# Graph attention, then a mixture of experts, on one core: the next window's scans and selections between the groups of this window's sums, the division beside the next expansion

## The chip, the core and the metric

The kernel runs on one core of a Trainium2 chip. A core has TensorE (PE: matrix products, with weight loads shown apart as PEld), VectorE (DVE), ScalarE (ACT), GpSimd (POOL, which issues the indirect gathers and scatters here) and SyncE (SP, which issues the other transfers); 16 DMA engines move the data. Each engine runs its instructions in the order in which they are written and waits on semaphores. The metric is the device time of one launch in microseconds (us), lower is better.

## What is computed

```python
def gat(x, edge_index, W, att_src, att_dst, bias):        # N = 6250 nodes, 8 heads of 32
    h = jnp.einsum('nf,fhd->nhd', x, W)
    a_src = jnp.sum(h * att_src, axis=-1)
    a_dst = jnp.sum(h * att_dst, axis=-1)
    src, dst = edge_index                                  # 206250 edges, sorted by dst
    e = jax.nn.leaky_relu(a_src[src] + a_dst[dst], 0.2)
    e_max = jax.ops.segment_max(e, dst, num_segments=N)
    e_exp = jnp.exp(e - e_max[dst])
    denom = jax.ops.segment_sum(e_exp, dst, num_segments=N)
    alpha = e_exp / (denom[dst] + 1e-16)
    out = jax.ops.segment_sum(h[src] * alpha[:, :, None], dst, num_segments=N)
    return jax.nn.relu(out.reshape(N, -1) + bias)
...
x = x + gat(layernorm(x), edge_index, W, att_src, att_dst, bias)
# 16 experts of 256 -> 512 -> 256, the best 2 of each token by gate, then a layernorm
x = x + moe(layernorm(x))
```

## The kernel before

The program has three parts. `build_graph` projects the layer-normed nodes into a table of rows (256 values of h and 8 of `a_src`) in HBM and makes a plan of windows. `attend` goes over 49 windows, and `experts` runs the mixture. The change is in `attend`, with a few constants in `build_graph`.

**A window** is up to 36 slots of 128 edges of one block of 128 nodes, in three thirds of 12 slots and nine groups of 4. For every slot GpSimd gathers 128 rows of the table (`gather`, L829) into one of two buffers `rows`. Two 0/1 matrices tie edges to nodes: `to_node_b` (bfloat16, made by VectorE in `edges_to_nodes` and widened to f32 by ScalarE in `widen`) and `to_edge` (f32, made by ScalarE in `nodes_to_edges` from a copy of the destinations on all partitions, which SP loads in `load_dst`). In one window:

- `third`, three times: the third's `a_src` values are copied (L908), turned by PE, scanned along the edges to a running maximum (L912), turned back, split into two bfloat16 parts (`end_hi`, `end_lo`) and selected by 24 bfloat16 products (L1170, L1171). Thirds 1 and 2 stand at the window's start, third 0 of the next window behind the logits.
- `tops`: the node's highest logit, and with it `vals` (L945): the node's `a_dst` and its maximum, 16 columns.
- `expand`: 36 f32 products bring `vals` from nodes to edges (L1181). `logits` adds, applies the leaky slope and subtracts the maximum; ScalarE exponentiates.
- `products` weights the rows (L968, nine operations of 4 slots) and `sums` adds them on PE (36 f32 products of 264 columns, L1191), accumulating in one bank.
- VectorE fades the accumulator (L1035), adds the sums (L1039), divides, adds bias and residual (`neg_mean` at L1056), and normalises the row (L1062); ScalarE makes its root in between.
- the router of the window before: `gate_turn`, `gate_score`, `gate_pick`, `gate_rank`, `places`.

What sets the order is the order in which each engine's list is written (`attend_window` of the engine). GpSimd may gather into a third of a buffer once the sums of the window two before have used it:

```python
pool.wait_ge(group_summed, NG * (j - 2) + (i + 1) * (TH // GS))
```

In the last window VectorE finds the slots of the first 29 token blocks (`find_slots`), and GpSimd then scatters these to the experts' queue with 58 indirect transfers (L851).

## Time and profile before

| | |
|---|---|
| median of 3 timed runs | 3648.11 us (3642.22 to 3649.89) |
| the profiled execution | 3652.99 us |
| its span, first to last instruction | 3650.9 us |
| PE, PEld busy | 2599.6 us (71%), 2242.9 us (61%) |
| DVE busy | 1778.2 us (49%) |
| ACT busy | 1398.6 us (38%) |
| POOL busy | 1765.2 us (48%) |
| mean granted clock of TensorE, as a share of full speed | 0.689 |

Busy shares are means over the whole program. The loop of windows and the experts have different limits, so what an edit in a window is worth is read from one window's order of time: which engine waits, and for what. In the rows below a number in brackets is the time for which the engine sat idle before the instruction, and behind the arrow stands what it waited for; "issue" is time in which it waited for nothing that the profile shows. An f32 product shows as two passes, each with its own weight load.

### The profile page before, as it was taken

Reading aid. Unit: us, or ns where it says so; the run is one execution under the profiler, and the core shown is the slowest. Engines: PE = TensorE matmul, PEld = TensorE weight load, DVE = VectorE, ACT = ScalarE, POOL = GpSimd, SP = SyncE. Lnnn points to the kernel's source line nnn. Section 1 sums busy time; section 2 is a strip of 40 time slices with the busy share of each in tenths; the row PEclk is TensorE's granted clock in tenths of the full one; section 3 lists DMA queues with packets and bytes.
Section 4 is the critical chain, followed back from the end, with each engine's and each line's share of the span. In section 5 each row is a group of like instructions: output and inputs, shape, how many; then the busy total and the mean of one; then the engine's idle time right before and its main releaser. Section 6 shows DMA issues by size and latency. Waiting matters only on the chain. (4 is left out here: it accounts for less than half of the span.)

```text
span 3650.9 us, 57429 instructions
## 1 busy us (share of the span) xinstructions
PE 2599.6 (71%) x14985; PEld 2242.9 (61%) x14986; DVE 1778.2 (49%) x5141; ACT 1398.6 (38%) x2753; POOL 1765.2 (48%) x1881
## 2 busy tenths in 40 slices
PE   6477776767676776767676767677776764799892
PEld 4356565656565665656565656556565653799782
DVE  5355554545555545555555555454555543011445
ACT  3243433333333424243333333342433330466673
POOL 0565545454646455554546464545545435500424
PEclk9565656666666656566666666565656665899996
DMA  4554435353534444443435343444434335722645
GB/s 148 169 158 128 147 115 158 104 160 109 159 119 150 132 132 138 126 154 111 156 108 163 119 152 127 139 132 129 147 115 157 107 98 175 282 69 71 188 143 162
DMA packets 227564, 506.96 MB, mean 139 GB/s; under 512 B 42956, under 2 KB 145066, under 8 KB 221086
## 3 DMA queue, kind: packets, MB, share of 16 engines
q0 software_dynamic: 89088, 250.06, 23.8%
q1 hardware_dynamic: 102192, 218.22, 17.3%
q10 hardware_dynamic: 36236, 38.13, 3.0%
q8 instruction: 19, 0.31, 0.0%
q14 instruction: 29, 0.24, 0.0%
HBM read 420.44 MB, written 87.46 MB: 139 GB/s over the span
## 5 line engine op out<-in xcount | busy, mean ns | idle before, releaser
L829 POOL DMA_INDIRECT arena<-table,idx x1639 | 1552.9, 947 | 1294.5 <-PE bank L1191 796.1
L1191 PE MATMUL bank<-arena 128*128 128x264 f32 x3528 | 900.7, 422 | 2.7 <-issue 2.5
L1181 PE MATMUL pair<-vals,arena 128*128 128x16 f32 x3528 | 761.3, 375 | 128.7 <-DVE drop L947 116.1
L1181 PEld LDWEIGHTS pair<-vals,arena 128*128 128x128 f32 x3528 | 756.3, 333 | 132.8 <-issue 127.9
L1191 PEld LDWEIGHTS bank<-arena 128*128 128x128 f32 x3528 | 741.9, 212 | 144.4 <-issue 2.5
L968 DVE TENSOR_TENSOR arena<-arena,bank 128x1024 f32<-128x1024 f32 x441 | 502.9, 1215 | 1.3 <-ACT arena L1125 1.3
L1082 ACT COPY yT<-bank 128x256 f32<-128x256 f32 x49 | 18.2, 372 | 1253.3 <-PE bank L1197 1253.3
L1162 PE MATMUL bank<-ident,a_src 128*96 128x128 f32 x147 | 65.9, 448 | 489.9 <-DVE a_src L908 489.9
L1162 PEld LDWEIGHTS bank<-ident,a_src 128*96 128x96 f32 x147 | 22.9, 156 | 534.6 <-DVE a_src L908 534.6
L1105 ACT ACTIVATE apart<-arena 128x512 f32<-128x512 int32 x441 | 312.3, 719 | 60.5 <-DMA arena<-dst_pad 17.2
L1113 ACT ACTIVATE arena<-apart,one 128x512 f32<-128x512 f32 x441 | 307.3, 707 | 0.0
L893 DVE TENSOR_TENSOR to_node_b<-arena,bank 128x512 bf16<-128x512 f32 x441 | 268.0, 681 | 14.2 <-DVE starts L877 14.2
L1490 POOL DMA_INDIRECT taken<-queue_out,slot x98 | 99.9, 1019 | 359.4 <-DVEq L1601 212.7
L953 DVE TENSOR_TENSOR logit<-arena,pair 128x288 f32<-128x288 f32 x49 | 22.2, 454 | 453.1 <-PE pair L1181 453.1
L1701 PE MATMUL bank<-xT,w_now 128*128 128x128 f32 x1824 | 231.2, 282 | 14.5 <-ACT xT L1638 14.5
L1094 ACT CAST arena<-to_node_b 128x512 f32<-128x512 bf16 x441 | 233.2, 612 | 0.0
L1131 ACT ACTIVATE square<-xy_out,neg_mean 128x256 f32<-128x256 f32 x49 | 24.9, 508 | 540.4 <-DVE neg_mean L1056 540.4
L1701 PEld LDWEIGHTS bank<-xT,w_now 128*128 128x128 f32 x1824 | 219.5, 197 | 16.8 <-ACT xT L1638 15.0
L1711 PE MATMUL bank<-arena,hT 128*128 x912 | 218.7, 384 | 4.6 <-DVE rows_out L1558 4.6
L1558 DVE TENSOR_TENSOR rows_out<-bank,b_b 128x256 f32<-128x256 f32 x114 | 48.4, 425 | 352.6 <-DMA queue_out<-rows_out 324.4
L1170 PE MATMUL bank<-end_hi,to_node_b 128*128 128x9 bf16 x1764 | 114.1, 171 | 138.9 <-DVE end_lo L923 138.9
L1170 PEld LDWEIGHTS bank<-end_hi,to_node_b 128*128 128x128 bf16 x1764 | 101.8, 104 | 173.8 <-DVE end_lo L923 165.0
(262 smaller groups left out, 2858.6 us busy)
## 6 DMA issues: line engine op xcount, KB each, us to landing
arena<-dst_pad SPq DMA_DIRECT2D x49, 2304.0 KB
arena<-table,idx POOLq DMA_INDIRECT x1639, 2.8
queue_in<-zeros SPq DMA_DIRECT2D x49, 384.0 KB, 4.5
arena<-in_L_ffn_w_dram ACTq DMA_DIRECT2D x32, 512.0 KB, 11.2
rows_in<-queue_in SPq DMA_DIRECT2D x114, 128.0 KB
queue_out<-rows_out ACTq DMA_DIRECT2D x114, 128.0 KB
queue_out<-zeros SPq DMA_DIRECT2D x49, 256.0 KB, 4.4
xy<-xy_out SPq DMA_DIRECT2D x49, 256.0 KB
```

What stands on the lines that cost most here:

```text
L829: nc.gpsimd.indirect_dma_start(rows[p][:, s, :], None, table[:, :], bass.IndirectOffsetOnAxis(ap=idx[:, p, s:s + 1], axis=0)).then_inc(row ...
L893: nc.vector.tensor_tensor(to_node_b[p][:, s, :], iota_n.unsqueeze(1).to_broadcast([P, GS, P]), ps_prep[p][:, 1, s].unsqueeze(2).to_broadca ...
L968: nc.vector.tensor_tensor(r, r, prob[:, s, :].unsqueeze(3).to_broadcast([P, GS, H, HD]), ALU.mult).then_inc(weighted, 1)
L1094: nc.scalar.copy(to_node[:, s, :], to_node_b[p][:, s, :]).then_inc(to_node_ready, 1)
L1105: nc.scalar.activation(apart[:, i % 2, :], dst_b[:, i * GS * P:(i + 1) * GS * P], ACT.Abs, bias=column(nbase, j)).then_inc(apart_ready, 1)
L1113: nc.scalar.activation(to_edge[:, i * GS:(i + 1) * GS, :].rearrange("p s e -> p (s e)"), apart[:, i % 2, :], ACT.Relu, bias=one[:, 0:1], s ...
L1170: nc.tensor.matmul(o, to_node_b[p][:, i * TH + q, :], end_hi[:, q, :], start=True, stop=False)
L1181: done = nc.tensor.matmul(ps_exp[:, s // (W // 2), s % (W // 2), :], to_edge[:, s, :], vals[:], start=True, stop=True)
L1191: done = nc.tensor.matmul(ps_sum, to_node[:, s, :], rows[p][:, s, :], start=(s == 0), stop=(s == W - 1))
L1490: nc.gpsimd.indirect_dma_start(taken[:, b % RING, c, :], None, queue_out[0:(LEAST_0 + NB * CLEAR_OUT) * P, :], bass.IndirectOffsetOnAxis(a ...
L1701: last = nc.tensor.matmul(ps_up[1 - p][:, f * P:(f + 1) * P], w1_now[:, 1 - p, c, f * P:(f + 1) * P], xT[:, 1 - p, c, :], start=(c == 0), ...
L1711: last = nc.tensor.matmul(ps_down[p][:, 0:D], hT[:, p, c, :], w2_sb[:, bass.ds(e, 1), c, :].rearrange("p o d -> p (o d)"), start=(c == 0), ...
```

## The change

- **Parts.** `vals` becomes three bfloat16 parts of the f32 values (`adst_parts`, split once at the end of `build_graph`; the maximum in two parts, and `top` is their sum), `to_edge` becomes bfloat16 and has two buffers, and `expand` runs three products a slot that add up in PSUM, 108 in all. `starts`, `node` and the constant `rep` become bfloat16 for `turn_ends`, which also makes the three `wall` products that `third` made before.
- **Order.** `third` is cut into `third_take`, `third_scan` and `third_ends` on VectorE, `third_turn`, `third_back` and `select` on PE. All three thirds and `tops` of window j + 1 now run in window j: the first between `expand` and the sums, the other two between the groups of sums, with `edges_to_nodes` of window j + 2 in three pieces of 12 slots. The post chain is cut into `fade_sums`, `add_sums` and `normalise`; the latter two of window j - 1 run at the start of window j.
- **SP and ScalarE.** The ends of the edges are loaded two windows earlier, and `load_dst` stands first in a window. ScalarE makes `spread` (the root) of the window before ahead of the exponentials, and `nodes_to_edges` in two pieces.
- **Last window.** `find_slots` moves from before the window's thirds to behind its products, the router of the window before and PE's last group.

```diff
-                    for q in range(GS):
-                        s = i * GS + q
-                        done = nc.tensor.matmul(ps_exp[:, s // (W // 2), s % (W // 2), :], to_edge[:, s, :], vals[:], start=True, stop=True)
+                    for s in range(i * GS, (i + 1) * GS):
+                        for q in range(PARTS):
+                            done = nc.tensor.matmul(ps_exp[:, s // (W // 2), s % (W // 2), :], to_edge[:, p, s, :], vals[:, q, :],
+                                                    start=(q == 0), stop=(q == PARTS - 1))
...
             def load(j, p, k, final):
                 if not final:
-                    sp.wait_ge(ends_read, j + 1)
-                    load_ends(j + 2, p)
+                    sp.wait_ge(to_edge_ready, NG * (j + 1))
+                    nc.sync.sem_inc(sp_went, 1)
+                    load_dst(j + 1)
+                    sp.wait_ge(ends_read, j + 3)
+                    load_ends(j + 4, p)
...
+                own.do(nc.vector.tensor_tensor(top_now[:], peak[:], old[:], ALU.max))
+                own.settle()
+                own.do(nc.vector.tensor_copy(vals[:, 0, H:2 * H], top_now[:]))
+                own.settle()
+                nc.vector.tensor_tensor(vals[:, 1, H:2 * H], top_now[:], vals[:, 0, H:2 * H], ALU.subtract).then_inc(vals_ready, 1)
```

VectorE's list for a window, as it is written now:

```diff
+                if later:
+                    add_sums(j - 1, q, k_last)
+                if not final:
+                    third_take(j + 1, q, k_next, 0)
+                    read_ends(j + 2, p, k + 1)
+                logits(j, p)
+                if not final:
+                    third_scan(j + 1, q, 0)
+                    take(j + 2, p)
+                    third_ends(j + 1, q, 0)
+                if later:
+                    normalise(j - 1, q)
+                for i in range(5):
+                    product(j, p, i)
...
+                product(j, p, 8)
+                if not final:
+                    edges_to_nodes(j + 2, p, 1)
+                if later:
+                    gate_pick(j - 1)
+                if not final:
+                    third_scan(j + 1, q, 2)
...
+                if not final:
+                    third_ends(j + 1, q, 2)
+                    edges_to_nodes(j + 2, p, 2)
+                fade_sums(j)
+                if not final:
+                    tops(j + 1, q, b_next)
+                if later:
+                    gate_rank(j - 1, b_last)
```

Three places show how it moves the lists.

VectorE before, window 1, from the ends of the next window's first third (L917 to L923) on; L968 is a product, L974 the start of the router:

```order
L917 TENSOR_TENSOR end_f<-bank,ends_at 128x96
L919 CAST end_hi<-ends_at 128x12
L921 CAST end_hi<-end_f 128x12x8
L923 TENSOR_TENSOR end_lo<-end_f,end_hi 128x12x8
L968 TENSOR_TENSOR arena<-arena,bank 128x4x256 x9
L974 TENSOR_TENSOR score<-bank,gate_bb 128x16
L976 COPY rank_now<-score 128x2
L977 MAX best<-score 128x8
L979 TENSOR_TENSOR gap<-best 128x1
```

VectorE with the change, the same window, from the scaled row on; L1006 is a product, L922 a piece of `to_node_b`, L940 the scan of a third, L949 to L954 its ends, L931 the read of the plan before the last third's copy:

```order
L1096 TENSOR_SCALAR xy_out<-xy_out,neg_mean,rstd 128x256
L1006 TENSOR_TENSOR arena<-arena,bank 128x4x256 x5
L933 COPY a_src<-arena 128x96
L922 TENSOR_TENSOR to_node_b<-arena,bank 128x1536
L940 SCALAR_TENSOR_TENSOR so_far<-wall,bank 96x128
L1006 TENSOR_TENSOR arena<-arena,bank 128x4x256 x2
L949 TENSOR_TENSOR end_f<-bank,end_hi 128x96
L952 CAST end_hi<-end_f 128x12x8
L954 TENSOR_TENSOR end_lo<-end_f,end_hi 128x12x8
L1006 TENSOR_TENSOR arena<-arena,bank 128x4x256
L931 TENSOR_LOAD plan
L931 ISA x2
```

The nine products no longer stand in a row: pieces of the next window's thirds and of the matrix after that stand between them, and the router follows later.

PE before, window 1, from the router's score to its ranks; L1191 are the sums:

```order
L1203 MATMUL bank<-gate_sb,yT 128x16 x2
L1191 MATMUL bank<-arena 128x264 x36
L713 TENSOR_LOAD plan
L713 ISA x2
L1209 MATMUL bank<-both,upper 128x16
L1210 ISA
L1210 MATMUL bank<-chosen,ones_b 128x16
```

PE with the change, the same window, from the first sums (L1298) on; L1304 turns the row of the window before, L1267 and L1271 turn the `a_src` of a third and its scan:

```order
L1298 MATMUL bank<-arena 128x264 x8
L1304 MATMUL bank<-ident,xy_out 128x128 x2
L1298 MATMUL bank<-arena 128x264 x4
L1267 MATMUL bank<-ident,a_src 96x128
L1298 MATMUL bank<-arena 128x264 x4
L1271 MATMUL bank<-ident,so_far 128x96
L1298 MATMUL bank<-arena 128x264 x4
```

The 36 sums are cut into groups, and behind the third, the fourth and later groups PE stands before a wait on VectorE's copy or scan of the next window.

VectorE before, at the start of the last window; L1246 to L1258 begin the slots of the first part:

```order
L713 ISA
L713 TENSOR_LOAD plan
L713 ISA x3
L713 TENSOR_LOAD plan
L713 ISA x2
L1246 COPY part_length<-bank 128x16
L1248 TENSOR_SCALAR part_blocks_i<-part_length 128x16
L1250 TENSOR_SCALAR part_blocks_i<-part_blocks_i 128x16
L1252 CAST part_blocks_f<-part_blocks_i 128x16
```

VectorE with the change, in the last window; L1050 to L1054 are the ranks of the window before, L1376 and L1378 begin the slots:

```order
L1050 ISA junk,rank_now<-bank,pick_now 128x16
L1050 ISA rank_now 128x1
L1050 ISA junk,rank_now<-bank,pick_now 128x16
L1050 ISA rank_now 128x1
L1052 ISA
L1052 TENSOR_TENSOR chosen<-chosen,both 128x16
L88 REGISTER_ALU
L1054 REGISTER_ALU
L1054 COPY rank<-rank_now 128x2
L88 REGISTER_ALU
L1376 COPY part_length<-bank 128x16
L1378 TENSOR_SCALAR part_blocks_i<-part_length 128x16
```

The slots no longer open the last window: the window's products, fading and the router's ranks stand ahead of them.

## Rows read from the trace of the kernel before

**Rows 1.** Groups by line, gathers: busy us, mean ns | idle before, releasers

```profile
L829 POOL DMA_INDIRECT arena<-table,idx x1639 | 1552.9, 947 | 1294.5 <-PE bank L1191 796.1 <-issue 488.2 <-DVE idx L884 10.3
```

**Rows 2.** One line, last operation of `vals`: ns min/median/max, first and last start

```profile
L945 DVE TENSOR_TENSOR vals<-peak,old x49: 166/166/168, 166.1 to 3012.7; 128x8 f32<-128x8 f32 x49
```

**Rows 3.** Timeline of one window: start us, duration us, line, operation [idle before]

```profile
1582.25 0.23 DVE L908 COPY a_src<-arena 128x96 f32<-128x96 f32 x1 [1.06 <-issue]
...
1588.31 15.54 PE L1181 MATMUL pair<-vals,arena 128*128 128x16 f32 x72 [2.63 <-DVE drop L947]
...
1589.46 5.47 DVE L893 TENSOR_TENSOR to_node_b<-arena,bank 128x512 bf16<-128x512 f32 x9 [0.33 <-DVE starts L877]
...
1605.35 0.31 DVE L961 TENSOR_SCALAR logit<-logit 128x288 f32<-128x288 f32 x1
...
1605.35 1.28 ACT L1122 ACT_TABLE_LOAD   x1
...
1607.71 0.26 DVE L917 TENSOR_TENSOR end_f<-bank,ends_at 128x96 f32<-128x96 f32 x1 [0.52 <-PE bank L1164]
...
1608.43 10.26 DVE L968 TENSOR_TENSOR arena<-arena,bank 128x1024 f32<-128x1024 f32 x9
...
1610.09 17.65 PE L1191 MATMUL bank<-arena 128*128 128x264 f32 x72
...
1617.85 0.95 POOL L829 DMA_INDIRECT arena<-table,idx  x1 [15.41 <-PE bank L1191]
...
1618.61 0.17 DVE L974 TENSOR_TENSOR score<-bank,gate_bb 128x16 f32<-128x16 f32 x1
...
1621.24 0.42 DVE L1035 TENSOR_TENSOR acc<-acc,fade 128x256 f32<-128x256 f32 x1
...
1627.78 0.43 DVE L1039 TENSOR_TENSOR acc<-acc,bank 128x264 f32<-128x264 f32 x1 [6.05 <-PE bank L1191]
...
1630.70 0.15 DVE L1056 TENSOR_SCALAR neg_mean<-total 128x1 f32<-128x1 f32 x1
...
1634.84 0.29 DVE L902 COPY wall<-bank 96x128 f32<-96x128 f32 x1 [1.03 <-issue]
...
1644.30 0.20 DVE L932 TENSOR_SCALAR none<-bank 128x36 f32<-128x36 f32 x1 [0.90 <-issue]
...
1646.89 15.54 PE L1181 MATMUL pair<-vals,arena 128*128 128x16 f32 x72 [2.63 <-DVE drop L947]
```

**Rows 4.** Timeline: first and last product of the selection of a third

```profile
1608.57 0.19 PE L1170 MATMUL bank<-end_hi,to_node_b 128*128 128x9 bf16 x1 [0.90 <-DVE end_lo L923]
...
1609.21 0.17 PE L1171 MATMUL bank<-end_lo,to_node_b 128*128 128x9 bf16 x1
```

**Rows 5.** One line, the gathers: first and last start, time to landing

```profile
L829 POOL DMA_INDIRECT arena<-table,idx x1639: 940/946/1152, 117.7 to 2953.9; - x183
DMA to landing us min/median/max: 2.7/2.8/9.6
```

**Rows 6.** Timeline, end of the attention: last slots, last scatter, first expert operation

```profile
3001.31 0.19 DVE L1268 CAST slot<-part_slot_f 128x58 int32<-128x58 f32 x1
...
3074.47 0.97 POOL L851 DMA_INDIRECT queue_in<-y_ring,slot  x1 [0.30 <-DMA queue_in<-y_ring,slot]
...
3086.31 0.09 DVE L1497 MEMSET row_x<- 128x32 f32 x1 [23.64 <-PEq L569]
```

**Rows 7.** By stretch: busy of PE, PEld, DVE, ACT, POOL; granted clock; DMA share

```profile
1600.00:1604.00 4.00, 4.00 (x21) 3.96 (x21) 0.12 (x1) 0.00 (x0) 1.89 (x2) 0.50 0.36 104
...
1612.00:1614.00 2.00, 2.00 (x8) 1.64 (x7) 2.00 (x2) 1.75 (x4) 0.00 (x0) 0.78 0.00 0
...
1614.00:1618.00 4.00, 4.00 (x19) 3.43 (x18) 4.00 (x5) 3.75 (x6) 0.15 (x1) 1.00 0.00 0
```

**Rows 8.** Timeline, first window: a gather and the products beside it

```profile
186.51 0.96 POOL L829 DMA_INDIRECT arena<-table,idx  x1 [0.30 <-issue]
186.57 10.26 DVE L968 TENSOR_TENSOR arena<-arena,bank 128x1024 f32<-128x1024 f32 x9
```

More of the change, by code:

```diff
@@ L48 @@
 MOST_LOGIT = 1.0
+PARTS = 3
 X = 16
@@ L789, in _ @@
             load_dst(0)
+            for p in range(2):
+                sp.wait_ge(ends_read, p + 1)
+                load_ends(2 + p, p)
             sp.wait_ge(zeros_made, 1)
-            sp.wait_ge(filled, 8)
+            sp.wait_ge(filled, FILLED)
             windows(sp, load)
@@ L802, in _ @@
             nc.sync.sem_inc(sp_went, 1)
+            for p in range(2):
+                sp.wait_ge(ends_loaded[p], 32 * (half + 2))
+                nc.sync.sem_inc(sp_went, 1)
             for b in range(PART):
@@ L1067, in attend_window @@
                     nc.vector.sem_inc(part_steps, 1)
             read_ends(0, 0, 0)
-            take_idx(0, 0)
+            take(0, 0)
             read_ends(1, 1, 0)
-            take_idx(1, 1)
+            for i in range(NT):
+                edges_to_nodes(0, 0, i)
             dve.wait_ge(consts, 48)
-            edges_to_nodes(0, 0)
-            third(0, 0, 0, 0)
+            take(1, 1)
+            for i in range(NT):
+                edges_to_nodes(1, 1, i)
+            for i in range(NT):
+                third_take(0, 0, 0, i)
+                third_scan(0, 0, i)
+                third_ends(0, 0, i)
@@ L1076, in _ @@
+            tops(0, 0, block_of(dve, 0))
             windows(nc.vector, attend_window)
@@ L1155, in third @@
-            def third(j, p, i):
+                nc.tensor.transpose(ps_prep[:, 0, :], src_f[:], ident[0:W, 0:W])
+                nc.tensor.matmul(ps_prep[:, 1, :], node[:], ident_b[:], start=True, stop=True)
+                nc.tensor.matmul(ps_prep[:, 2, :], starts[:, 1:P + 1], ident_b[:], start=True, stop=True)
+                for i in range(NT):
+                    done = nc.tensor.matmul(ps_wall[:, i * P:(i + 1) * P], rep_b[:, i, :], starts[:, 0:P], start=True, stop=True)
+                done.then_inc(ends_turned, 1)
@@ L1212, in attend_window @@
             def attend_window(j, p, k, final):
+                q = 1 - p
                 later = not (isinstance(j, int) and j == 0)
+                expand(j, p)
+                if not final:
+                    third_turn(j + 1, 0)
+                    turn_ends(j + 2, p)
+                    third_back(j + 1, 0)
+                    select(j + 1, q, 0)
+                after(pe, sum_taken, j)
+                sums(j, p, 0)
+                sums(j, p, 1)
+                if later:
+                    gate_turn(j - 1, q)
+                sums(j, p, 2)
+                if not final:
+                    third_turn(j + 1, 1)
+                sums(j, p, 3)
+                if not final:
+                    third_back(j + 1, 1)
+                sums(j, p, 4)
+                if not final:
+                    select(j + 1, q, 1)
+                if later:
+                    gate_score(j - 1)
+                sums(j, p, 5)
+                if not final:
+                    third_turn(j + 1, 2)
+                sums(j, p, 6)
+                if not final:
+                    third_back(j + 1, 2)
+                sums(j, p, 7)
+                if later:
+                    places(j - 1)
+                if not final:
+                    select(j + 1, q, 2)
+                sums(j, p, 8)
                 if final:
@@ L1216, in attend_window @@
                     nc.tensor.matmul(ps_part, ones_b[:], chosen[:, 0, :], start=True, stop=True).then_inc(part_lengths, 1)
-                third(j, p, 1)
-                third(j, p, 2)
-                expand(j)
-                if not final:
-                    turn_ends(j + 2, p)
-                if later:
-                    gate_turn(j - 1, 1 - p)
-                if not final:
-                    third(j + 1, 1 - p, 0)
-                if later:
-                    gate_score(j - 1)
-                sums(j, p)
-                if later:
-                    places(j - 1)
-                if final:
                     gate_turn(j, p)
@@ L1237, in _ @@
             turn_ends(1, 1)
-            third(0, 0, 0)
+            for i in range(NT):
+                third_turn(0, i)
+                third_back(0, i)
+                select(0, 0, i)
             windows(nc.tensor, attend_window)
```

318 lines of the change are left out of this document (178 added, 140 removed).

## The prediction, made before the change was run

> **What bounds the kernel now.** I read the groups by line first, for what GpSimd does and waits for [rows 1]; then the first and last start of an operation that runs once a window, for the length of a window [rows 2]; then the timeline of one window, to see which waits end last [rows 3]; then the program's end. GpSimd issues 1639 gathers, 947 ns each and 0.30 between, (1552.9 + 488.2) / 49 = 41.65 us a window, and then waits some 17 us, 796.1 / 46, until the first sums release a buffer [rows 1]. The operation that runs once a window is the one that makes `vals`, from which the expansion starts; I call its end V. It starts 49 times, from 166.1 to 3012.7 [rows 2], so a window lasts (3012.7 - 166.1) / 48 = 59.30 us, and the attention loop takes 2847 us of the 3651. In the window that starts at 1588.31 [rows 3] the time is one chain, end to end: expansion 15.54; logits to 1605.66, 1.81; the first third of the next window to 1608.43, 2.77; a product before the first sum, 1.66; sums 17.65; from sums to the scaled row, 1627.78 to 1633.81 (the next start less its idle 1.03), 6.03; two reads of the plan 1.03; two thirds to 1644.30, 9.46; peaks to the next expansion 2.59. These make 58.5, and the next expansion starts 58.58 after this one. No engine is full in it: PE runs two of the pieces, VectorE the rest, and GpSimd sits idle for 15.41 before 1617.85 [rows 3].
>
> **What the change takes from that chain.** (a) *Expansion.* 36 f32 products of 16 columns, 72 passes in the trace, become 108 in bfloat16. The trace has no stream of that length; the nearest is a selection, 24 bfloat16 products with as many weight loads, one every (1609.21 - 1608.57) / 23 = 28 ns [rows 4]. 108 of these are 3.0 us. From above, the cost of an f32 pass today, 15.54 / 72 = 0.216, makes 23.3. I take 3.0, the row that has this type and shape of weights. The Trainium skill (TensorE: Matmul & The Clock Gate, section "Wait — 56ns, not 53.3ns?") gives about 62 ns for each small matmul as the bound where hardware decoding is off; by that figure, an estimate, the expansion takes 6.7 and the new chain below 39.2, and no run here shows it. (b) *Division.* The post chain leaves the gap between sums and expansion: peaks are made before the last group of sums is done, and the division runs on VectorE while PE expands. (c) *Two thirds* leave it too, as pieces between products and sums.
>
> **The new chain, counted from V.** VectorE first does two short adds and the ranks of the window before, about 1.1 (eight operations like those of 0.15 to 0.2 in [rows 3]), and reads the plan twice, 1.03 or, with the loop's branch, more: 2.5. Add and divide, 1627.78 to 1630.85, 3.07: 5.6. Copying `a_src` and reading ends: today the latter lies in the 1.15 between 1588.31 and 1589.46; I take 1.0 for both: 6.6. PE's expansion ends at 3.2, so this hides it unless it takes over 6.4. Logits 1.81: 8.4. Then scan, wider copies, ends of the first third, and scaling: today's 2.77, less one PE turn (0.6), plus 0.3 and 0.6: 11.4. ScalarE's square root and exponentials, with two table loads of 1.28 [rows 3] and some 2 us of short activations behind the 5.6, end near 10.2 and stay hidden. A product is 10.26 / 9 = 1.14, so sums start at 12.6.
>
> From 11.4 VectorE has nine products (10.26); the selection matrix of the window after next in three pieces (5.47, today hidden behind the expansion, now in the chain); two thirds (copy 0.23, scan some 0.5, and 0.72 from 1607.71 to 1608.43: 1.45 each); a plan read before the third copy (1.06 idle at 1582.25); routing 2.63 (1618.61 to 1621.24); fading 0.6; and a wait of some 1.5 for PE's first turn, which stands behind three groups of sums [rows 3]. 24.4 in all: 35.8. Peaks with two more small operations, 3.0: the next V at **38.8**. On PE, 17.65 of sums from 12.6, two more selections of 0.8 with a stall each, the turns and the router's small products, together 5.3, put the last selection's end near 35.5; 2.6 of peaks then make 38.1. So both engines reach the next V together, and 20.5 us leave the chain.
>
> **What is late next.** GpSimd. A buffer comes free a third at a time with the sums; the copy for the last third, at 26.4 in the new window, needs the last gather of the next window. With a chain of 38.8 and 41.65 of gathers GpSimd never waits: sums 0 to 2 are done near 20, before it ends the window it is at. The window becomes 41.65, and the copy waits about 3 us. Behind it stand, in VectorE's order, the last product, two pieces of the matrix, routing and peaks; PE stands before its turn and the last three groups. SP's queue is moved too: ends are loaded two windows ahead, and the wide copy of destinations comes first in SP's window, 2304 KB once ScalarE has read the copy before, in the second half of a window and so beside the last gathers. A gather lands 2.8 after its issue in the median and 9.6 at most [rows 5]. That can hold up a third copy by 6.8 in single windows; GpSimd goes on issuing meanwhile, so V shifts and the 41.65 stay. I take **42.2** a window: 41.65, and 0.55 for windows in which one has to wait for the other.
>
> **Start and end.** Before the first window a few small operations and the split constants come in, some 3 us. At the end the change costs. The slots of the first part of tokens are found today at the start of the last window, at 3001.31 + 0.19 = 3001.5, which is 11.4 before the last V (3012.9), and 58 scatters follow until 3075.4, 73.9 us beside the last window [rows 6]. The change puts the slots behind the last products, the ranks of the window before and all sums: products end near V + 20.5, the eighth group of sums near V + 27.6, ranks and the ninth by V + 29.7, the slots themselves take 4.8: V + 34.5. So the scatters end 45.9 later after V than today, with 10.9 more to the first expert operation (3086.31) as now [rows 6].
>
> **The sum.** The profiled execution took 3652.99, 4.9 over the median of the three timed runs. New last V: 166.2 + 3 + 48 x 42.2 = 2195; today's is 3012.9: 818 saved; 46 given back: 772. 3653 - 772 = 2881, less the 4.9 to the median: 2876, said as **2880**. What follows 3086.31 stays as it is. At the bare 41.65 it is 2854.
>
> **Rivals.**
> 1. *The chain is longer than I count.* Then VectorE and PE set the window, and each 1 us over 42.2 is 48 us. Waits that a sum of durations does not hold (PE's turns behind groups, 0.05 to 0.1 at each of dozens of hand-overs) make 43 to 47 likely: 2918 to 3110. For it: the margin is only 3 us. Against it: the pieces are measured ones, with their hand-overs in them. Chance 0.31.
> 2. *PE's clock stays low in the sums.* Today it is at 0.50 (1.2 GHz) through the expansion, although PE is busy all of it, and is at 1.00 (2.4 GHz) from some 3 us into the sums on [rows 7]. The 14.7 us from 1613 to 1627.7 would double: chain 38.8 + 14.7 = 53.5, time 2880 + 48 x 11.3 = 3420. Against it: in the new order PE is still busy for most of the 23 us from its first group to its last. The Trainium skill (TensorE: Matmul & The Clock Gate, Part 1) calls the low state the default that activity releases; by that rule sums cut apart by waits could stay in it, and the trace agrees so far that a sum starts low after PE's waits. Chance 0.07.
> 3. *Bfloat16 buys nothing:* a pass costs 0.216 as in f32, the expansion 23.3, logits start at 23.6 and not at 6.6, the window is 55.8 and the time 3530. This is the case in which the change doesn't do what it says. The selection's 28 ns speaks against it. Chance 0.05.
> 4. *Slower: gathers slow down beside VectorE.* Today GpSimd idles through nearly all products; now it issues beside all of them. The first gather starts at 117.7 [rows 5]; with 3 for the start and 15 from the last gather to V, the time is even when the last V comes 45.9 earlier than now, at (3012.9 - 45.9 - 15 - 120.7) / 1639 = 1.73 a gather. At 1.8 the time is 3767. Against it: in the first window gathers and products do run together, and a gather there takes 0.96 with 0.30 before it, as elsewhere [rows 8]. Chance 0.03. The Trainium skill (SBUF — State Buffer, the box on "DVE blocks DMA") says that a VectorE operation in a two-port mode keeps GpSimd from writing descriptors; by that rule the gathers could stretch, and the first window's rows show no such stall.
>
> **How the numbers follow.** GpSimd-bound near 42: 0.53, 2850 to 2915. Rival 1: 0.31, up to 3110. These hold 0.84, and the range is 2850 to 3120; rivals 2 to 4 lie above it. A measurement of this kernel can tell about 0.2%, 7 us, from no change: faster 0.96, same 0.01 (between rivals 3 and 4), slower 0.03.
>
> **What would show it.** Right: GpSimd's idle before gathers falls from 1294 us to little more than the 488 between issues, and its 17 us waits on sums vanish; V to V is 42 to 43; 108 products expand in 3 to 4 us; logits no longer wait for the expansion; the copy for a window's last third waits for a gather's DMA; scatters begin after the last sums and end some 46 later after the last V. Wrong: a window of 45 with GpSimd still idle (rival 1, and VectorE's waits tell where), sums of 30 us with the clock at 0.50, an expansion over 10 us, or gathers far over 1.25 apart.

## The result, and the profile after the change

| | before | after |
|---|---|---|
| median of 4 timed runs | 3646.77 us | 2911.62 us (2908.53 to 2915.22) |
| ratio, 95% interval | | 0.7985 (0.7971 to 0.7999) |
| the profiled execution, its span | 3652.99, 3650.9 us | 2908.53, 2906.7 us |
| mean granted clock of TensorE | 0.689 | 0.783 |

The forecast was 2880 us with a range of 2850 to 3120: the sign, the mechanism and the range held, and the time is 32 us over the forecast.

The page of after, busy time of the engines and their share of the span:

```profile
PE 1888.9 (65%) x16605; PEld 1551.4 (53%) x16606; DVE 1759.1 (61%) x4758; ACT 1404.1 (48%) x2753; POOL 1768.1 (61%) x1883
```

Only PE does much less work than before (2599.6 us then); the same work of VectorE and GpSimd stands in a shorter span.

Groups by line of after (busy us, mean ns | idle before, what ended it). L852 are the gathers, L1298 the sums, L1290 the expansion, L992 the first operation of the logits, L933 the copies of `a_src`, L1071 the addition of the sums:

```profile
L852 POOL DMA_INDIRECT arena<-table,idx x1639 | 1555.3, 949 | 539.1 <-issue 484.3 <-PE bank L1298 41.0 <-DVE idx L913 13.8
L1298 PE MATMUL bank<-arena 128*128 128x264 f32 x3528 | 1022.7, 446 | 59.5 <-issue 59.0 <-DVE arena L1006 0.4
L1290 PE MATMUL pair<-vals,arena 128*128 128x16 bf16 x5292 | 143.8, 171 | 110.1 <-DVE vals L981 110.1
...
L933 DVE COPY a_src<-arena 128x96 f32<-128x96 f32 x147 | 32.0, 218 | 236.1 <-DMA arena<-table,idx 234.2
...
L992 DVE TENSOR_TENSOR logit<-arena,pair 128x288 f32<-128x288 f32 x49 | 22.2, 454 | 7.4 <-DVE starts L901 7.1 <-issue 0.2
...
L1071 DVE TENSOR_TENSOR acc<-acc,bank 128x264 f32<-128x264 f32 x49 | 21.0, 429 | 146.6 <-issue 146.6
```

The row of L852 answers [rows 1]: GpSimd waited 796.1 us for sums before, 41.0 now, so it issues gathers almost without a break. The row of L992 says that logits no longer wait for the expansion. The row of L933 is the new wait: 234.2 us for gathers that have not landed, 4.9 a window.

One line of after, the last operation of `vals` (count, ns, first and last start), which answers [rows 2]:

```profile
L981 DVE TENSOR_TENSOR vals<-top_now,vals x49: 166/166/226, 165.4 to 2220.7; 128x8 bf16<-128x8 f32 x49
```

A window lasts (2220.7 - 165.4) / 48 = 42.82 us, against 59.30.

The timeline of after through one window and the begin of the next (start us, duration us, engine, line, operation, [idle before]), answering [rows 3]:

```profile
1495.74 0.17 DVE L981 TENSOR_TENSOR vals<-top_now,vals 128x8 bf16<-128x8 f32 x1
...
1498.44 0.43 DVE L1071 TENSOR_TENSOR acc<-acc,bank 128x264 f32<-128x264 f32 x1 [1.49 <-issue]
...
1502.12 0.45 DVE L992 TENSOR_TENSOR logit<-arena,pair 128x288 f32<-128x288 f32 x1 [0.16 <-DVE starts L901]
...
1506.34 5.74 DVE L1006 TENSOR_TENSOR arena<-arena,bank 128x1024 f32<-128x1024 f32 x5
...
1507.65 6.79 PE L1298 MATMUL bank<-arena 128*128 128x264 f32 x16 [1.08 <-issue]
...
1521.09 0.95 POOL L852 DMA_INDIRECT arena<-table,idx  x1 [0.30 <-issue]
...
1521.34 0.35 SPq L771 DMA_DIRECT2D arena<-dst_pad  x1
...
1529.36 0.21 DVE L933 COPY a_src<-arena 128x96 f32<-128x96 f32 x1 [8.01 <-DMA arena<-table,idx]
...
1541.55 0.17 DVE L981 TENSOR_TENSOR vals<-top_now,vals 128x8 bf16<-128x8 f32 x1
...
1541.95 2.89 PE L1290 MATMUL pair<-vals,arena 128*128 128x16 bf16 x108 [2.79 <-DVE vals L981]
...
1547.54 0.43 DVE L1071 TENSOR_TENSOR acc<-acc,bank 128x264 f32<-128x264 f32 x1 [4.79 <-issue]
```

The expansion takes 2.89 us, 26.8 ns a product. V is at 1495.91, logits start 6.2 later, products 10.4, sums 11.7, and the copy for the last third 33.4 later, where it ends an idle time of 8.01. Counting through GpSimd's list, the last gather that this copy needs is the one that starts at 1521.09; it landed by 1529.36, 8.3 later, and between the two, at 1521.34, SP issued the wide load of the destinations (2304 KB).

The windows come in two kinds, in turn, as the loop writes two. In the second of a pair, above, add starts 2.5 after V; in the first of a pair, behind the loop's branch, 5.8 after (1547.54 - 1541.72), with 4.79 of "issue". The window before the one shown, of the first kind, lasted 41.84 (V 1454.07 to 1495.91) and the one shown 45.81.

The end of after, one line each: the slots of the first part, the 58 scatters, the first operation of the experts (first and last start):

```profile
L1398 DVE CAST slot<-part_slot_f x1: 193/193/193, 2256.3 to 2256.3; 128x58 int32<-128x58 f32 x1
L874 POOL DMA_INDIRECT queue_in<-y_ring,slot x58: 967/972/1017, 2256.8 to 2329.5; - x58
L1627 DVE MEMSET row_x<- x1: 85/85/85, 2341.4 to 2341.4; 128x32 f32 x1
```

### The profile page after: what moved, and what is told of

Same layout as the page of the kernel before. It is cut to its first block and busy times, and to the rows that moved or that the text cites. A ratio compares the mean times of both kernels' runs of the same rounds, so it can differ in the third digit from the quotient of the medians.

```text
span 2906.7 us, 60657 instructions
## 1 busy us (share of the span) xinstructions
PE 1888.9 (65%) x16605; PEld 1551.4 (53%) x16606; DVE 1759.1 (61%) x4758; ACT 1404.1 (48%) x2753; POOL 1768.1 (61%) x1883
## 5 line engine op out<-in xcount | busy, mean ns | idle before, releaser
L852 POOL DMA_INDIRECT arena<-table,idx x1639 | 1555.3, 949 | 539.1 <-issue 484.3
L1298 PE MATMUL bank<-arena 128*128 128x264 f32 x3528 | 1022.7, 446 | 59.5 <-issue 59.0
L1298 PEld LDWEIGHTS bank<-arena 128*128 128x128 f32 x3528 | 752.3, 223 | 210.6 <-issue 62.1
L1006 DVE TENSOR_TENSOR arena<-arena,bank 128x1024 f32<-128x1024 f32 x441 | 513.7, 1209 | 9.0 <-DVE end_lo L954 4.7
L1210 ACT ACTIVATE arena<-apart,one 128x512 bf16<-128x512 f32 x441 | 302.5, 706 | 0.0
L1191 ACT CAST arena<-to_node_b 128x512 f32<-128x512 bf16 x441 | 240.5, 615 | 120.4 <-PE bank L1298 109.7
L1267 PE MATMUL bank<-ident,a_src 128*96 128x128 f32 x147 | 52.7, 358 | 372.6 <-DVE a_src L933 372.6
L922 DVE TENSOR_TENSOR to_node_b<-arena,bank 128x1536 bf16<-128x1536 f32 x150 | 262.0, 1749 | 12.3 <-DVE end_lo L954 9.9
L1764 ACT COPY w_now<-arena 128x1024 f32 x114 | 119.2, 1045 | 230.4 <-issue 112.1
L1267 PEld LDWEIGHTS bank<-ident,a_src 128*96 128x96 f32 x147 | 20.7, 140 | 390.3 <-issue 331.5
L1290 PE MATMUL pair<-vals,arena 128*128 128x16 bf16 x5292 | 143.8, 171 | 110.1 <-DVE vals L981 110.1
L1290 PEld LDWEIGHTS pair<-vals,arena 128*128 128x128 bf16 x5292 | 139.4, 99 | 129.9 <-issue 125.6
L1841 PEld LDWEIGHTS bank<-arena,hT 128*128 128x128 f32 x912 | 166.8, 193 | 23.4 <-issue 5.1
L933 DVE COPY a_src<-arena 128x96 f32<-128x96 f32 x147 | 32.0, 218 | 236.1 <-DMA arena<-table,idx 234.2
```

The lines of the kernel that those rows point to most:

```text
L852: nc.gpsimd.indirect_dma_start(rows[p][:, s, :], None, table[:, :], bass.IndirectOffsetOnAxis(ap=idx[:, p, s:s + 1], axis=0)).then_inc(row ...
L922: nc.vector.tensor_tensor(to_node_b[p][:, s, :], iota_n.unsqueeze(1).to_broadcast([P, TH, P]), ps_prep[:, 1, s].unsqueeze(2).to_broadcast( ...
L1006: nc.vector.tensor_tensor(r, r, prob[:, s, :].unsqueeze(3).to_broadcast([P, GS, H, HD]), ALU.mult).then_inc(weighted, 1)
L1191: nc.scalar.copy(to_node[:, s, :], to_node_b[p][:, s, :]).then_inc(to_node_ready, 1)
L1210: nc.scalar.activation(to_edge[:, p, i * GS:(i + 1) * GS, :].rearrange("p s e -> p (s e)"), apart[:, i % 2, :], ACT.Relu, bias=one[:, 0:1] ...
L1290: done = nc.tensor.matmul(ps_exp[:, s // (W // 2), s % (W // 2), :], to_edge[:, p, s, :], vals[:, q, :], start=(q == 0), stop=(q == PARTS ...
```

## What the prediction left open

Most of what lies over the forecast is in the window's length: (42.82 - 42.2) x 48 = 30. GpSimd's own work is (1555.3 + 484.3) / 49 = 41.62 a window, and its 41.0 of waits for sums make 0.85 more. Of the 13.8 for indices 11.1 stand before the first gather, ahead of all windows. My theory after reading the two traces: the load of the destinations makes the last gathers of a window land late, V shifts, and because only two buffers exist, GpSimd then waits for the sums of the shifted window. Its rivals: the chain of VectorE and PE is the bound after all (rival 1 of the prediction), or the uneven windows come from the loop's branch and the late landings cost nothing. Two more questions go with it: which part of the gain is bfloat16's and which the order's, and whether the 46 us given back at the end have to be.

## Experiments

### Fewer gathers

The kernel leaves out every second gather of a window's first two thirds:

```diff
                 def fetch(s):
+                    if s < 2 * TH and s % 2 and not (isinstance(j, int) and j < 2):
+                        return
...
-                    dve.wait_ge(rows_gathered[p][i], 16 * TH * (k + 1))
+                    dve.wait_ge(rows_gathered[p][i], 16 * TH + 8 * TH * k)
```

> The changed kernel with every second gather of the first two thirds left out from window 2 on (the rows of two windows before stay in their place, so the result is another one): GpSimd has 21.4 gathers, 26.8 us, a window. Theory 1 (gathers set the pace): the windows fall to the chain alone, (40.7 + 37.4) / 2 = 39.0 us, total near 2912 - 48 x 3.8 = 2730 us. Theory 2 (the chain sets the pace already and the waits for gathers are incidental): 42.8 a window, 2912 us. If the chain that I counted was too short, windows lie between.

Measured: 2742.62 us (one run). The gathers' group, and three starts of the last operation of `vals` in the timeline:

```profile
L854 POOL DMA_INDIRECT arena<-table,idx x1075 | 1027.2, 956 | 886.6 <-PE bank L1300 573.1 <-issue 302.2 <-DVE idx L915 11.4
```

```profile
1075.67 0.17 DVE L983 TENSOR_TENSOR vals<-top_now,vals 128x8 bf16<-128x8 f32 x1
...
1113.36 0.17 DVE L983 TENSOR_TENSOR vals<-top_now,vals 128x8 bf16<-128x8 f32 x1
...
1154.22 0.17 DVE L983 TENSOR_TENSOR vals<-top_now,vals 128x8 bf16<-128x8 f32 x1
```

GpSimd now waits 573.1 us for sums, and the windows are the chain's own: 37.7 and 40.9 in turn, 39.3 on average of the two. Theory 1 holds: the chain alone is below 41.65, gathers set the pace in the changed kernel, and rival 1 falls. The 3.2 between the two kinds agree with the 3.3 more of "issue" behind the loop's branch.

### The load of the destinations later

SP waits until the third copy of the window has been made:

```diff
                     sp.wait_ge(to_edge_ready, NG * (j + 1))
                     nc.sync.sem_inc(sp_went, 1)
+                    sp.wait_ge(a_src_ready, NT * (j + 1))
+                    nc.sync.sem_inc(sp_went, 1)
                     load_dst(j + 1)
```

> The changed kernel with the 2304 KB load of the destinations issued only after the window's third copy of a_src, so that it no longer runs beside the last gathers of that window. Theory 1 (this load makes the last gather land 5 to 9 us after its start in half of the windows, and the shift makes GpSimd wait for sums in the next one): the copy's waits fall from 234 to some 60 us, every last gather lands 2.8 after its start, window 41.7 to 42.1, total 2865 to 2885 us. Theory 2 (the uneven windows come from the loop's branch, and the late landings cost nothing in the mean): 2912 us. Against it: the load now ends near V, and ScalarE needs it at V + 10; if it is late, more than 2912.

Measured: 2875.34 us (2873.27 to 2879.39), ratio to before 0.7884 (0.7871 to 0.7898), 36 us under the changed kernel. Its groups of gathers and copies:

```profile
L854 POOL DMA_INDIRECT arena<-table,idx x1639 | 1552.8, 947 | 510.0 <-issue 490.4 <-DVE idx L915 11.1 <-PE bank L1300 8.5
...
L935 DVE COPY a_src<-arena 128x96 f32<-128x96 f32 x147 | 31.1, 212 | 228.6 <-DMA arena<-table,idx 226.7
```

One of its windows, the last gather, the copy that needs it and the load:

```profile
1503.03 0.95 POOL L854 DMA_INDIRECT arena<-table,idx  x1 [0.30 <-issue]
...
1505.76 0.21 DVE L935 COPY a_src<-arena 128x96 f32<-128x96 f32 x1 [5.68 <-DMA arena<-table,idx]
...
1506.87 0.35 SPq L771 DMA_DIRECT2D arena<-dst_pad  x1
```

The last gather lands within 2.7 of its start, the load follows the copy, GpSimd's waits for sums fall from 41.0 to 8.5, and a window lasts 42.12 (166.8 to 2188.5), the first two, in which nothing is ahead yet, among them. Theory 1 holds in time and place. The trace of after shows the same without an edit. Of its third copies behind the first window 33 wait for their last gather. In the ten in which the load is issued 1.1 us or more after that gather's start, the copy follows 2.8 to 2.9 us after the start; in the 23 in which it is issued earlier, 4.3 to 8.9 us after. One of its numbers was wrong: the copies still wait 226.7 us in all, not 60. They wait less for the landing and as much more for the gather itself, since V comes earlier while GpSimd cannot go faster; that wait costs nothing.

### A shorter tail behind the third copy

VectorE makes the last product and the other two pieces of the selection matrix ahead of the third copy, and PE the seventh group of sums ahead of its turn:

```diff
                 product(j, p, 7)
-                if not final:
-                    third_take(j + 1, q, k_next, 2)
                 product(j, p, 8)
                 if not final:
                     edges_to_nodes(j + 2, p, 1)
+                    edges_to_nodes(j + 2, p, 2)
+                    third_take(j + 1, q, k_next, 2)
...
-                if not final:
-                    third_turn(j + 1, 2)
                 sums(j, p, 6)
                 if not final:
-                    third_back(j + 1, 2)
+                    third_turn(j + 1, 2)
                 sums(j, p, 7)
+                if not final:
+                    third_back(j + 1, 2)
```

> The changed kernel with the third copy of a_src moved behind the last product and the two later pieces of the selection matrix on VectorE, and PE's turn for it behind the seventh group of sums. Theory 1 (windows lose 1.2 us to GpSimd because V comes late after a late gather): the tail from the copy to V falls from 12.4 to some 8.5, the copy's waits by some 4 us in every second window, GpSimd no longer waits for sums, window 41.8 to 42.1, 2865 to 2885 us. Theory 2 (the tail is a chain of hand-overs in which the moved pieces were cover): the tail stays above 11 and the windows without a wait become longer: 2912 us or more.

Measured: 2879.47 us (2874.05 to 2880.22), ratio 0.7879 (0.7866 to 0.7893). Its gathers:

```profile
L852 POOL DMA_INDIRECT arena<-table,idx x1639 | 1557.2, 950 | 510.4 <-issue 491.7 <-DVE idx L913 12.3 <-PE bank L1297 6.4
```

This run leaves the load where it is and shortens what stands behind the copy (from the copy to V 9.3 in the window whose copy is at 1514.90, against 12.4 in the window shown above). GpSimd's waits for sums fall in the same way, to 6.4, and the window is 42.22 (167.3 to 2194.0). So a late landing costs only where the time from the copy to the next sums has no slack; either cure takes it away, and both come out within 0.6 us a window of GpSimd's own 41.65.

### How long may the expansion be

Three runs lengthen the expansion in the new order, and one takes the parts without the order. The first runs each of the 108 products five times:

```diff
-                        for q in range(PARTS):
+                        for q in [q for r in range(5) for q in range(PARTS)]:
```

> The changed kernel with each of the 108 products of the expansion run five times over (540 products, same values at the end), so that the expansion is as long as the f32 one was, 540 x 27 ns = 14.5 us, in the new order. Theory 1 (gathers set the pace, and the chain has room only in every second window, where the third copy waits some 8 us for a gather): in windows that follow the loop's branch logits start at V + 9.8 today and at V + 15 then, 5.1 later with no room; in the others they start 8.7 later, mostly taken up by the wait: 2.5 to 4.5 a window, 3030 to 3130 us. Theory 2 (the chain sets every window): 6.9 a window, 3240 us. Theory 3 (the order alone makes the gain, the type of the expansion is hidden): 2912 us, as now.

Measured: 3247.8 us (one run), near the number of theory 2, but the trace shows two kinds of windows. PE's expansion in one behind the loop's branch (five pieces), and in the next:

```profile
357.65 0.56 PE L1290 MATMUL pair<-vals,arena 128*128 128x16 bf16 x16 [4.69 <-issue]
360.91 3.54 PE L1290 MATMUL pair<-vals,arena 128*128 128x16 bf16 x127 [2.71 <-issue]
364.85 6.92 PE L1290 MATMUL pair<-vals,arena 128*128 128x16 bf16 x254 [0.40 <-issue]
372.44 3.54 PE L1290 MATMUL pair<-vals,arena 128*128 128x16 bf16 x127 [0.67 <-issue]
377.62 0.57 PE L1290 MATMUL pair<-vals,arena 128*128 128x16 bf16 x16 [1.65 <-issue]
...
409.38 14.88 PE L1290 MATMUL pair<-vals,arena 128*128 128x16 bf16 x540 [2.44 <-DVE vals L981]
```

Behind the branch PE stops four times inside the stream (2.71 + 0.40 + 0.67 + 1.65 = 5.4) and starts late; in the next window the same 540 run through. The length of the expansion is the same in both, so the stops do not come from it; that PE waits there for the added code is argued and not shown. The Trainium skill (Runtime: NRT & Kernel Launch, section "Instruction fetch mechanics") says that a taken branch breaks the sequential prefetch of instructions; the trace agrees in so far as long stops stand behind the branch alone (from the fifth window on 3.7 to 7.0 us in each of these windows, 0 to 0.6 in each of the others). As a test of the order this run was ill made, so the next two lengthen the expansion with few instructions:

```diff
                 after(pe, logits_ready, 2 * j)
+                for i in range(32):
+                    nc.tensor.matmul(pair[:, 288:416], ident[:], iota_n, start=True, stop=True)
```

> The changed kernel with 32 f32 products of 128 columns, of the identity and a constant into columns of PSUM that nothing reads, ahead of the 108 of the expansion: 10 to 17 us of PE's time between V and the logits, as the f32 expansion took, with 32 instructions in place of the 432 of the run with products repeated, whose code PE had to wait for behind the loop's branch. Theory 1 (the order has room for 6 to 9 us of expansion, and beyond it every us shows): logits start at about V + 15 in place of V + 6.2 and V + 9.8; windows 46.0 and 45.5 on a chain of 37.7 and 40.9, GpSimd waits for sums in all of them; about 2912 + 48 x 3.0 = 3055 us. Theory 2 (the waits for code were not what made that run slow): 49.7 a window, 3250 us. Theory 3 (the expansion's length is hidden in the new order): 2912 us.

Measured: 2889.45 us (one run), less than the changed kernel itself and outside all three expectations; theory 3 is nearest. Its expansion, and its groups of sums and copies:

```profile
1522.24 8.88 PE L1287 MATMUL pair<-arena,ident 128*128 128x128 f32 x64 [2.51 <-DVE vals L981]
1530.96 2.87 PE L1292 MATMUL pair<-vals,arena 128*128 128x16 bf16 x108
```

```profile
L1300 PE MATMUL bank<-arena 128*128 128x264 f32 x3528 | 965.0, 427 | 57.3 <-issue 56.9 <-DVE arena L1006 0.4
...
L933 DVE COPY a_src<-arena 128x96 f32<-128x96 f32 x147 | 32.8, 223 | 98.3 <-DMA arena<-table,idx 96.3
```

An expansion of 11.7 us costs nothing here. Two things can pay for it. The granted clock is 0.876 in the mean, and a sum takes 427 ns in place of 446. And the load of the destinations, which follows ScalarE's matrices, comes later: in the window shown at 1510.00, behind the copy at 1509.92, where in the window of after it stood 8.0 ahead of the copy; the copies' waits fall from 234.2 to 96.3. GpSimd's waits for sums are 14.9 us. Which of the two brings how much was not separated. With 46 products in place of 32:

> As the run with 32 f32 products ahead of the expansion, with 46: by that run's 8.88 us for 32, 12.8 + 2.9 = 15.7 us from V to the last product, which is what the f32 expansion took. It gives the order's share without the parts. Theory 1 (beyond some 10 to 12 us every us of expansion is in the chain): logits start 4 us later than with 32, where undisturbed windows took 40.8 in both kinds, so 44.8 a window, GpSimd waits for sums in all, about 2889 + 48 x (44.8 - 42.3) = 3010 us. Theory 2 (the higher clock that the longer work brings the sums goes on paying for it): under 2930 us.

Measured: 3002.33 us (3000.43 to 3004.23), ratio 0.8215 (0.8193 to 0.8237); its logits and its gathers:

```profile
L992 DVE TENSOR_TENSOR logit<-arena,pair 128x288 f32<-128x288 f32 x49 | 22.3, 454 | 300.8 <-PE pair L1292 300.8
```

```profile
L852 POOL DMA_INDIRECT arena<-table,idx x1639 | 1556.7, 950 | 615.0 <-issue 470.4 <-PE bank L1300 123.5 <-DVE idx L913 21.1
```

Theory 1 holds: a window is 44.52 (166.4 to 2303.3), logits wait 6 us a window for PE and GpSimd waits for sums again. This is the order with an expansion as long as the f32 one: 644 us under the 3646.77 of before. The parts without the order are the kernel before with three bfloat16 products a slot in place of the f32 one (and the operations that split the maximum):

```diff
-                        done = nc.tensor.matmul(ps_exp[:, s // (W // 2), s % (W // 2), :], to_edge[:, s, :], vals[:], start=True, stop=True)
+                        for r in range(PARTS):
+                            done = nc.tensor.matmul(ps_exp[:, s // (W // 2), s % (W // 2), :], to_edge[:, s, :], vals[:, r, :],
+                                                    start=(r == 0), stop=(r == PARTS - 1))
```

> The kernel before with the three bfloat16 parts in the expansion and nothing else of the change. Theory 1: the expansion falls from 15.5 to 2.9 us, but VectorE's reads and selection matrix behind V, 6.9 us, which it hid, now set the logits: 8.6 saved, 0.6 lost to the operations that split the maximum, 8.0 a window: window 51.3, 3647 - 48 x 8.0 = 3263 us; GpSimd still waits some 9 us a window for the sums. Theory 2 (all of the shorter expansion shows): 12 a window, 3070 us. Theory 3 (parts buy nothing without the order): 3647 us.

Measured: 3341.45 us (one run), 305 under the same 3646.77; a window is 52.85 (165.0 to 2701.6). One window of it:

```profile
1482.45 3.04 PE L1202 MATMUL pair<-vals,arena 128*128 128x16 bf16 x108 [3.16 <-DVE vals L963]
...
1483.51 5.47 DVE L907 TENSOR_TENSOR to_node_b<-arena,bank 128x512 bf16<-128x512 f32 x9 [0.25 <-DVE starts L891]
1488.90 0.44 DVE L973 TENSOR_TENSOR logit<-arena,pair 128x288 f32<-128x288 f32 x1
...
1495.26 18.69 PE L1213 MATMUL bank<-arena 128*128 128x264 f32 x72
```

Theory 1 names the right piece, the selection matrix that the long expansion hid and that now sets the logits, but it counted 1.5 us a window too much. The sums took 18.69 here and 17.65 in [rows 3], which is 1.0 of it; the rest was not found. Order with the stand-in 644, parts alone 305, both 735: by this the parts are worth 91 us in the new order, since what they shorten is mostly hidden there. The 91 is not exact, because no run has the f32 expansion itself in the new order. The products that stand in for it raise the mean clock to 0.885. In the run with the products repeated, the windows without the long stops took 46.2 us in the mean, with 14.88 of expansion; by these, an estimate, the parts are worth 48 x (46.2 - 42.8) = 163 us.

### The end

The slots at the start of the last window (VectorE, and PE's product for their counts ahead of the expansion):

```diff
+                if final:
+                    nc.vector.sem_inc(part_steps, 1)
+                    dve.wait_ge(part_lengths, 1)
+                    find_slots(nc, Steps(dve, part_steps, 2), ps_part, 0.0, pick, rank, 0, PART, slot=slot, **part
+                               ).then_inc(part_slots, 1)
                 if later:
                     add_sums(j - 1, q, k_last)
```

> The changed kernel with the slots of the first part found at the start of the last window, as before the change, ahead of everything else there. Theory 1 (the end of attention is the 58 scatters, which begin when the slots are there): slots at V + 6.3 in place of V + 35.6, 29 us less: 2880 to 2885 us. Theory 2 (the last window itself, or the rows that the scatters send, is as late): less than 10 us.

Measured: 2882.59 us (2880.91 to 2885.53), ratio 0.7891 (0.7878 to 0.7905): 29 less, as theory 1 has it. The scatters, which waited 56.7 us for the slots in after:

```profile
L874 POOL DMA_INDIRECT queue_in<-y_ring,slot x58 | 56.4, 973 | 44.5 <-DVE slot L1400 27.1 <-issue 16.7 <-DMA queue_in<-y_ring,slot 0.6
```

27.1 of wait are left, so the same lines were put at the start of the window before the last, with the last pair of windows written out behind the loop, together with the later load:

```diff
-            with eng.Fori(1, half) as k:
+            with eng.Fori(1, half - 1) as k:
...
+            near = eng.snap(half - 1).with_bounds(min_val=NB // 2 - 1, max_val=MAXW // 2 - 3)
+            body(2 * near, 0, near, False)
+            body(2 * near + 1, 1, near, NEAR)
             body(2 * half, 0, half, True)
```

> The later load of the destinations, and the slots found at the start of the window before the last (the last pair of windows is written out behind the loop for it), when GpSimd has some 10 gathers left. Theory 1: scatters begin right behind the last gather and the rows of the first blocks, at about V - 16 in place of V + 35.9 of the last V: 48 to 52 us less than the run with the later load alone (2875), 2823 to 2830 us. Theory 2 (the last window then ends the stage, at V + 44 and later by the slots' 4.8): some 35 us less, 2840 us.

Measured: 2834.38 us (2831.61 to 2834.94), ratio 0.7758 (0.7745 to 0.7771), 41 under the later load alone, between the two expectations. The scatters:

```profile
L880 POOL DMA_INDIRECT queue_in<-y_ring,slot x58: 967/971/1176, 2183.2 to 2256.2; - x58
its engine sat idle before it (us, times) until:
  issue: 16.8, 55
  DMA y_ring<-xy: 11.3, 1
```

The slots are there at 2158.5, and the scatters begin at 2183.2, 11.3 behind the last gather, when the first rows to be sent have been loaded. They still end the stage, so theory 2 does not hold. They begin 9 us ahead of the last V and not 16: theory 1 named the rows of the first blocks but put no time on loading them.

All three changes together:

> The later load of the destinations, the later third copy, and the slots in the window before the last, together. Theory 1 (with either of the first two the window is already at GpSimd's 41.65 and a start of some 6 us): no more than 0 to 5 us under the run without the later copy (2834), 2828 to 2836 us. Theory 2 (the chain still costs in some windows): 10 us or more under it.

Measured: 2832.08 us (2828.76 to 2836.04), ratio 0.7746 (0.7730 to 0.7762). Theory 1 holds: with the window already at GpSimd's pace the shorter tail adds nothing that can be told from 2834. This kernel and the one without the later copy beat both the kernel before and the changed one.

## Why the prediction was right, and where it was off

| step | predicted | measured |
|---|---|---|
| 108 bfloat16 products | 3.0 us | 2.89 |
| logits after V | 6.6 | 6.2, behind the loop's branch 9.8 |
| the chain alone | 38.8 | 39.3 (fewer gathers) |
| GpSimd's own work | 41.65 a window | 41.62 |
| gathers beside VectorE | as before, 947 ns | 949 ns |
| window | 42.2 | 42.82 |
| slots after the last V | 34.5 | 2256.5 - 2220.9 = 35.6 |
| last scatter to first expert operation | 10.9 | 10.9 |
| total | 2880 | 2911.62 |

*Expansion.* The selection's 28 ns was the right row; the measured pace is 26.8. The 62 ns a product of the Trainium skill (TensorE: Matmul & The Clock Gate, section "Wait — 56ns, not 53.3ns?") did not show; the floor of about 25 ns that the same section gives for small products is the one that agrees. Rival 3 fell with it. But a price four times as high need not have cost anything: with 11.7 us of expansion after V one run took 2889, with faster sums and a later load beside it. The prediction's cover of 6.4 for the expansion was too small; it counted what stands ahead of the logits on VectorE and not the slack of the whole chain against GpSimd.

*Chain.* The sum of pieces gave 38.8, and the run with fewer gathers 39.3. The missing half microsecond is in the reads of the plan: I took 2.5 to the add in every window, and it is 2.5 in one kind and 5.8 in the other, 1.65 more on average; other pieces were taken a little too long. Rival 1 had the hand-overs right as a kind of cost but not in size.

*Clock.* Rival 2 saw a real effect. In after, two stretches, of the sums alone (columns: stretch, length, PE busy, PEld busy, granted clock, DMA share, GB/s):

```profile
1507.60:1514.30 6.70, 6.65 (x16) 5.03 (x16) 0.54 0.76 226
1514.50:1523.20 8.70, 7.76 (x32) 5.66 (x32) 1.00 0.46 123
```

The first two groups run at 0.54, near the lower level of 1.2 GHz, after PE's waits, the later ones at 2.4 GHz, as in [rows 7]. That costs 6.79 - 2 x 1.95 = 2.9 us in this window (a group of eight passes at full clock takes 1.95), not the 14.7 of the rival, and the chain stays below the gathers with it.

*What is late next.* This is the term of the sum that was too small: "V shifts and the 41.65 stay", and 0.55 for windows in which one waits for the other. Measured, it is 42.82 - 41.65 = 1.17. The late landings are there as foreseen (8.3 us after the start, inside the 9.6 of [rows 5]), but in about every second window rather than in single ones, and GpSimd does not always go on issuing: after a shifted V it came to the end of its two buffers and waited. A row of after, in the window before the one shown:

```profile
1479.66 0.95 POOL L852 DMA_INDIRECT arena<-table,idx  x1 [3.97 <-PE bank L1298]
```

Such waits, 41.0, with the 2.7 for indices that fall into the windows, make 0.9 of it. The other 0.3 arises once, in the first windows, in which nothing is ahead yet: the first V comes 8.9 after the last gather of its window (156.74), the last V 21.8 after its own (2199.1), and the 13 between them are 0.27 in each of 48. In the run with the later load the waits for sums fall by 32.5 and those for indices by 2.7, which is its gain of 36. It takes 2875, next to the prediction's own sum of 2876 for a kernel whose gathers go on.

*Start and end.* V of the first window came at 165.6 and not 3 us later than before; the end cost 35.6 + 73.9 + 10.9 after the last V, 1 more than forecast; what follows stayed as it was (2908.53 - 2341.4 = 567 us, 567 before). So the profiled execution is 30 - 4 + 1 = 27 over the 2881 that the prediction had for it. That the medians differ by 32 is in part chance: the prediction took 4.9 off to come to the median and rounded 2876 up to 2880, and the profiled execution of after happens to lie 3 below its median. The giving back at the end was right, and the runs show that it was not needed.

*Gathers.* Rival 4 fell: 949 ns beside all the products. The rule of the Trainium skill (SBUF — State Buffer, "DVE blocks DMA"), that a VectorE operation in a two-port mode keeps GpSimd from writing descriptors, does not show in the mean time of a gather; no run here tells whether any of VectorE's operations was in that mode.

## What to carry to other kernels

When a reordering makes a queue of transfers the bound, the next thing to look at is the time from "the last transfer has landed" to "the buffer is free again": with two buffers, any delay in it beyond the chain's slack stops the issuer, and a mean of the issuer's work is then too low a floor. A large load that nobody waits for yet should be issued behind the small ones that somebody does wait for. And an operation that becomes five times shorter (15.54 to 2.89 us) is worth only what it takes from the stage that remains: here a fifth of the kernel's time came off, and by the two stand-ins for the long expansion, an estimate, over three quarters of that would have come without the shorter type.

## What the runs showed of the hardware that was not expected

- A gather of 128 rows lands 2.7 to 2.9 us after its start when the 2304 KB load is not issued beside it (dst_later), and 8.3 when it is issued 0.25 after it (after). The Trainium skill (DMA: Bandwidth & Descriptors, section "SWDGE vs HWDGE vs iDMA") says that each DMA engine takes its queues in turn; the trace agrees in direction, and no run here tells queueing in the engines from another cause.
- More work for PE between V and the sums made the sums faster: 32 f32 products that nobody reads raised the mean granted clock from 0.783 to 0.876 and took a sum from 446 to 427 ns.
- In a loop, code that is added right behind the branch can cost more than its running time: 432 further products cost PE 5.4 us of stops inside the stream in a window behind the branch and at most 0.6 in the others. VectorE's own list shows the branch as 4.79 of "issue" against 1.49.
